# Cross-attention with a token branch: new load order, dense third keys and fold, key products inside the loop

## The edit

The loads of the small constants and the context go behind the fourth query block, Wk_ca behind the fifth, and the last chunk of x and `sel` behind Wv_ca. The high part of x is made on VectorE and that of Wq on ScalarE. TensorE gets filler products (`steady`) on a constant tile. Third keys, fold and third values are computed with the small operand as weights, 32 columns wide, in separate column groups, and brought back by products with small 0/1 matrices (`pick_k`, `pick_f`, `pick_v`). First keys move into round 0 of the loop. The maximum takes its scores per pair of tiles, two sets of 256 columns, with a lag of 2 rounds. Both value halves and two transposes of probabilities stand behind the loop.

```diff
@@ loads
             for k in range(KT):
                 sp.dma_start(xT[:, 0, k, :], xt_in[0, :, k, :]).then_inc(xq_in[k], 16)
-                sp.dma_start(wq_f[:, k, :], wq_in[k]).then_inc(xq_in[k], 16)
-                if k == 2:
-                    sp.dma_start(ctxT[:, :, :], ctxT_in).then_inc(wkca_s, 16)
-                    sp.dma_start(wkca[:, :, :], wkca_in).then_inc(wkca_s, 16)
+                sp.dma_start(wq_f[:, k, :], wq_in[k]).then_inc(wq_s[k], 16)
+                if k == 3:
                     for to, of in ((ident[:, :], ident_in), (masks[:, :], masks_in), (caq[:, :], caq_in), (wcaT[:, :, :], wcaT_in)):
                         sp.dma_start(to, of).then_inc(small_in, 16)
+                    sp.dma_start(ctxT[:, :, :], ctxT_in).then_inc(wkca_s, 16)
+            sp.dma_start(wkca[:, :, :], wkca_in).then_inc(wkca_s, 16)
             sp.dma_start(wqT[:, :, :], wqT_in).then_inc(wqT_s, 16)
             sp.dma_start(wk[:, :, :], wk_in).then_inc(wk_s, 16)
...
@@ TensorE ahead of the loop
+            def steady(n):
+                for _ in range(n):
+                    mul(PS[:, 7, :], warm[:, 0:P], warm[:, :], start=True, stop=True)
+            def token_keys():
+                pe.wait_ge(wkca_s, 32)
+                for f in range(2):
+                    for c in range(CT):
+                        last = mul(PS[c * SLOTS:(c + 1) * SLOTS, 5 + f, 0:HALF], ctxT[:, c, P - SLOTS:P], wkca[:, c, f * HALF:(f + 1) * HALF],
+                                   start=True, stop=True)
+                last.then_inc(ckp_ps, 1)
+            def token_keys_T():
...
+                for m in range(KT):
+                    last = mul(PS[:, 5, m * DW:(m + 1) * DW], part[0:TROWS, m * P:(m + 1) * P], pick_k[0:TROWS, :], start=True, stop=True)
+            def fold_Wq():
+                pe.wait_ge(ckb_made, 1)
+                pe.wait_ge(wqT_s, 16)
+                for j, f in [(j, f) for f in range(2) for j in range(R)] + [(R, 0), (R, 1)]:
+                    row = (j if j < R else f) * SLOTS
+                    last = mul(PS[row:row + SLOTS, 6 + f, 0:HALF], ckb[:, j, :], wqT[:, j, f * HALF:(f + 1) * HALF], start=(j < R),
+                               stop=(j == R or j != f), skip_group_check=True)
+            def fold_T():
...
+                for m in range(KT):
+                    last = mul(PS[:, 6, m * YW:(m + 1) * YW], part[:, m * P:(m + 1) * P], pick_f[:, :], start=True, stop=True)
...
-            for k in range(KT):
-                if k == 4:
-                    pe.wait_ge(small_in, SMALL)
-                    pe.wait_ge(as_made, 1)
-                    tokens_T(7).then_inc(aTm_ps, 1)
-                    key_part(0)
+            pe.wait_ge(warm_made, 1)
+            steady(10)
+            for k in range(KT - 1):
                 for n in range(3):
                     queries(k, n)
-                    if k == 4 and n == 0:
-                        key_part(1)
+            queries(4, 0)
+            token_keys()
+            queries(4, 1)
+            token_keys_T()
+            queries(4, 2)
+            pe.wait_ge(small_in, SMALL)
+            pe.wait_ge(as_made, 1)
+            tokens_T(7).then_inc(aTm_ps, 1)
+            pe.wait_ge(aTm_made, 1)
+            steady(5)
+            fold_Wq()
+            pe.wait_ge(fpd_made, 1)
+            steady(2)
+            fold_T()
@@ the loop and what follows, TensorE
-            def scores(d):
+            def scores(g):
...
+                for o in range(2):
+                    for r in range(R):
+                        rows = slice(r * SLOTS, (r + 1) * SLOTS)
+                        last = mul(PS[0:NQ, r, o * 2 * P:(o + 1) * 2 * P], aTm[rows, o, :], gT[rows, g * 2 * P:(g + 1) * 2 * P],
+                                   start=True, stop=True)
...
             def third_values(n):
...
+                    for c in range(CT):
+                        last = mul(PS[c * SLOTS:(c + 1) * SLOTS, 4, 0:HALF], ctxT[:, c, P - SLOTS:P], wvca[:, c, n * HALF:(n + 1) * HALF],
+                                   start=True, stop=True)
...
-            for g in range(PAIRS + LAG):
+            for g in range(PAIRS + 1):
                 if g >= LAG:
                     scores(g - LAG)
+                if FIRST_AT <= g < FIRST_AT + 3:
+                    third_values(g - FIRST_AT)
                 if g < PAIRS:
                     folded(g)
-                if 1 <= g <= PAIRS:
+                if g == 0:
+                    for n in range(2):
+                        key_part(n)
+                if g >= 1:
                     keys_T(g - 1)
-                for kind, n in EARLY.get(g, ()):
-                    steps[kind](n)
+                if g in EARLY:
+                    first_scores(EARLY[g])
+            first_scores(EARLY[PAIRS + 1])
+            scores(PAIRS - 1)
+            for f in range(2):
+                value_half(f)
             pe.wait_ge(ml_made, 1)
             tokens_T(0).then_inc(aTs_ps, 1)
-            value_half(1)
+            for n in range(2):
+                probs_T(n)
@@ second loop
-                if p > 1:
-                    sums_of(p - 2)
                 if p in LATE:
                     kind, n = LATE[p]
                     steps[kind](n)
+                if p >= 3 and p % 2 == 1:
+                    sums_of(p - 3)
+                    sums_of(p - 2)
```

More of the change, by code:

```diff
@@ L36 @@
 SLOTS = 32
+TROWS = CT * SLOTS
 PACK = 16
@@ L60 @@
 PIECE_AT = {p: n for n, p in enumerate(PIECES)}
[L61 to L72, removed]
+LAG = 2
+FIRST_AT = 4
+HALF_PIECES = len(PIECES) // 2
+EARLY = {g: g - 2 for g in range(2, PAIRS + 2)}
+LATE = {n: ("t", n + 2) for n in range(2 * RT - 2)}
+LATE.update({2 * RT + n: ("w", n) for n in range(4)})
+UNIT_BANK = {("k", 0): 5, ("k", 1): 0, ("v", 0): 5, ("v", 1): 4}
+UNIT_BANK.update({("b", n): bank for n, bank in enumerate((5, 5, 5, 5, 5, 5, 6, 7))})
+UNIT_BANK.update({("t", n): bank for n, bank in enumerate((5, 6, 5, 6, 7, 5, 6, 7))})
+VW_AT = 2 * RT + 4
 O_BANK = (6, 7, 2, 3, 0)
@@ L217, in build @@
         xq_in = [sem(f"xq_in{k}") for k in range(KT)]
+        wq_s = [sem(f"wq_in{k}") for k in range(KT)]
         small_in, wkca_s, wqT_s, sel_s = sem("small_in"), sem("wkca_in"), sem("wqT_in"), sem("sel_in")
@@ L336, in _ @@
             nc.gpsimd.memset(ybuf[:, :, :, YW], 1.0).then_inc(y_one, 1)
-            keys_rest()
+            keys_rest(0)
+            keys_rest(1)
+            pool.wait_ge(sel_s, 16)
+            nc.gpsimd.tensor_copy(sel[:, :], sel_f[:, :]).then_inc(sel_made, 1)
+            normed(0)
+            normed(1)
             third_values_rest()
-            normed(0)
             wout_hi(0)
             wout_hi(1)
-            normed(1)
             wout_hi(2)
@@ L360, in copy, with query_hi, keys_hi @@
                 return nc.scalar.activation(to, of, ACT.Copy)
+            act.wait_ge(one_made, 1)
+            nc.scalar.activation(spare[:, :], one[:, :], ACT.Exp)
             for k in range(KT):
-                act.wait_ge(xq_in[k], 32)
-                copy(x_hi[:, k, :], xT[:, 0, k, :]).then_inc(xwh_made, 1)
-                copy(wq_hi[:, k, :], wq_f[:, k, :]).then_inc(xwh_made, 1)
+                act.wait_ge(wq_s[k], 16)
+                copy(wq_hi[:, k, :], wq_f[:, k, :]).then_inc(wh_made, 1)
+            act.wait_ge(ckp_ps, 1)
+            copy(part[0:TROWS, 0:HALF], PS[0:TROWS, 5, 0:HALF]).then_inc(ckpa_made, 1)
+            def query_hi(m):
+                act.wait_ge(a_ps, m + 1)
+                copy(q_hi[:, m, :], PS[:, m, :]).then_inc(qh_made, 1)
+            for m in range(3):
+                query_hi(m)
+            act.wait_ge(fp_ps, 1)
+            copy(part[:, 0:HALF], PS[:, 6, 0:HALF]).then_inc(fpa_made, 1)
+            for m in range(3, KT):
+                query_hi(m)
+            def keys_hi(f):
+                act.wait_ge(kf_made, (3, KT)[f])
+                of = slice(f * HALF_PIECES, (f + 1) * HALF_PIECES)
+                copy(kT_hi[:, of, :], kT_f[:, of, :]).then_inc(kTh_made, 1)
             def key_part(n):
@@ L413, in second_exps @@
                 nc.scalar.activation(e[p % E_BUFS].rearrange("p (s n) -> p s n", s=SETS), ps, ACT.Exp, scale=SCALE).then_inc(e_made, 1)
-            steps = {"v": value_half, "b": exps}
-            act.wait_ge(kf_made, KT)
-            copy(kT_hi[:, :, :], kT_f[:, :, :]).then_inc(kTh_made, 1)
-            for g in range(PAIRS + LAG):
-                if 1 <= g <= PAIRS:
+            for g in range(PAIRS + 1):
+                if FIRST_AT <= g < FIRST_AT + 2:
+                    third_part(g - FIRST_AT)
+                if g >= 1:
                     keys_T(g - 1)
+                if g == PAIRS:
+                    exps(EARLY[PAIRS - 1])
+                if g == 1:
+                    keys_hi(0)
                 if g < PAIRS:
                     y(g)
-                if g == 4:
-                    third_values()
-                for kind, n in sorted(EARLY.get(g, ()), key=lambda unit: unit[0] != "v"):
```

(181 more changed lines are left out.)

87 lines of the change are left out of this document (48 added, 39 removed).

## The computation

```
B, S, H = 2, 2048, 640; 8 heads of 80; context: 124 rows + 4 tokens, 384 wide
enc, ca = ctx[:, :124], ctx[:, 124:]
query = x @ Wq                                   # all f32
hs = mha(query, enc @ Wk, enc @ Wv)
ca_q1 = einsum('btc,th->bch', ca, Wq_ca)[:, indices]   # 384 distinct rows
ca_hs1 = mha(ca_q1, x, x)
ca_hs2 = mha(ca_hs1 @ Wq, ca @ Wk_ca, ca @ Wv_ca)      # the third attention
out = (hs + ca_hs2) @ Wout + b_out + x
```

## Baseline

| what | value |
|---|---|
| measured time, median of 3 | 143.78 us |
| the profiled execution: its own time; span of its slowest core | 143.66 us; 142.1 us |
| spans of the 8 cores | 137.1 to 142.1 us |
| busy share PE, VectorE (DVE), ScalarE (ACT), GpSimd (POOL) | 88%, 42%, 35%, 25% |
| first TensorE idle, up to the first query product | 8.2 us |
| Wk: issued at 11.40 us, then on the chain for | 18.82 us |
| `fold_Wq` L656, 50 records | 6.3 us |
| third keys L647, 30 records | 4.2 us |
| key products L687, 30 records; six of them at full clock | 5.5 us; 0.75 us |
| WqT, from issue to landing | 16.5 us |
| first scores of one half tile on the chain, L800 | 1.20 us |
| granted clock of TensorE in 28 to 32, 32 to 36, 85 to 90, 90 to 95 us | 0.89, 0.68, 0.57, 0.74 |

### One profiled run, no edit

One profiled execution on the slowest core, in us unless ns is written; L12 is line 12 of the kernel. 1 busy time (PEld: TensorE's weight loads), 2 busy tenths in 40 slices (PEclk: granted clock), 3 DMA queues, 4 the chain that ended last, 5 costly groups with the idle time before them and its releaser, 6 DMA issues.

```text
span 142.1 us, 2797 instructions; the slowest of 8 cores (137.1 to 142.1 us)
## 1 busy us (share of the span) xinstructions
PE 125.2 (88%) x1028; PEld 105.5 (74%) x1028; DVE 60.1 (42%) x111; ACT 50.0 (35%) x126; POOL 35.1 (25%) x39
## 2 busy tenths in 40 slices
PE   0069999949999999999999855999999999999992
PEld 0057889749999989989988623777777554999991
DVE  0066126110416628387987958054500228504031
ACT  0463033001006636036556633475554635010000
POOL 4000300001000530001743953993000000394000
PEclk9999999986999999999999995599999999999999
DMA  3998999999501880282000000000000009300422
GB/s 69 247 296 277 315 330 333 318 320 364 210 23 18 249 294 0 47 324 97 0 5 0 0 0 0 0 5 0 0 5 2 0 7 337 130 0 0 184 98 86
DMA packets 4557, 17.73 MB, mean 125 GB/s; under 512 B 862, under 2 KB 1374, under 8 KB 3776
## 3 DMA queue, kind: packets, MB, share of 16 engines
q1 hardware_dynamic: 4544, 17.56, 37.5%
HBM read 16.25 MB, written 1.31 MB: 124 GB/s over the span
## 4 chain that ended last, share of the span: by engine, by line
PE 71%; DMA 13%; SPq 7%; DVE 4%; issue 2%; ACT 1%; DVEq 0%; ACTq 0%
DMA wk<-in_wk 13%; PE PS L719 13%; PE PS L893 13%; PE PS L847 5%; PE PS L834 5%; PE PS L857 4%; PE PS L800 4%; PE PS L687 4%; PE PS L755 4%; PE PS L810 3%; PE PS L656 3%; PE PS L668 3%; PE PS L781 3%; DVE mpart L523 2%; PE PS L766 2%
## 5 line engine op out<-in xcount | busy, mean ns | idle before, releaser
L719 PEld LDWEIGHTS PS<-fold,xT 128*128 128x128 f32 x160 | 18.4, 192 | 1.4 <-issue 1.4
L719 PE MATMUL PS<-fold,xT 128*128 128x56 f32 (+1 forms) x160 | 19.2, 276 | 0.0
L523 DVE TENSOR_REDUCE mpart<-PS 98x4 f32<-98x2048 f32 x8 | 18.2, 2273 | 1.5 <-PE PS L748 1.5
L668 PE MATMUL PS<-x_hi,wq_hi 128*128 128x512 f32 x25 | 9.8, 479 | 8.2 <-ACT wq_hi L360 8.2
L413 ACT ACTIVATE e<-PS 128x784 f32<-128x784 f32 x16 | 13.1, 825 | 7.3 <-PE PS L834 7.3
L403 ACT ACTIVATE ex<-PS,neg 128x124 f32<-128x124 f32 x32 | 11.3, 368 | 8.6 <-DVE neg L530 8.6
L355 POOL TENSOR_TENSOR xres<-xres,bias 128x640 f32<-128x640 f32 x4 | 6.2, 1576 | 25.9 <-DMA bias<-in_bias 25.9
L893 PE MATMUL PS<-wo_hi,oT_hi 128*128 128x320 f32 x40 | 12.5, 312 | 0.0
L893 PE MATMUL PS<-wo_lo,oT_hi 128*128 128x320 f32 x40 | 12.4, 309 | 0.0
L893 PE MATMUL PS<-wo_hi,oT_lo 128*128 128x320 f32 x40 | 12.4, 309 | 0.0
L668 PEld LDWEIGHTS PS<-x_hi,wq_hi 128*128 128x128 f32 x25 | 5.2, 217 | 8.9 <-issue 8.2
(11 more groups left out here) (108 smaller groups left out, 225.0 us busy)
## 6 DMA issues: line engine op xcount, KB each, us to landing
xT<-in_xt SPq DMA_DIRECT2D x3, 1280.0 KB, 22.2
wq_f<-in_wq SPq DMA_DIRECT2D x5, 320.0 KB, 7.5
wqT<-in_wqT SPq DMA_DIRECT2D x1, 1600.0 KB, 16.5
wo_f<-in_wout SPq DMA_DIRECT2D x1, 1600.0 KB, 6.7
xT<-in_xt SPq DMA_DIRECT2D x5, 256.0 KB, 6.4
xres<-in_xres SPq DMA_DIRECT2D x1, 1280.0 KB, 5.8
wkca<-in_wkca SPq DMA_DIRECT2D x1, 960.0 KB, 10.8
wk<-in_wk SPq DMA_DIRECT2D x1, 960.0 KB, 18.8
```

The source lines that it names most:

```text
L523: nc.vector.tensor_reduce(mpart[:, :, d // 2].rearrange("p (r o) -> p o r", o=2)[:, d % 2, :], PS[0:NQ, 0:R, :], AX.X, ALU.max)\
L668: last = mul(PS[:, m, :], w[:, k, m * P:(m + 1) * P], xx[:, k, :], start=(k == 0 and n == 0), stop=(k == KT - 1 and n == 2))
L719: last = mul(PS[:, 6 + g % 2, c0:c0 + len(hs) * GW], xT[:, n, j, at:at + P], fold[:, PIECE_AT[j, hs[0]]:PIECE_AT[j, hs[-1]] + 1, :].rearra ...
```

## Timing with the edit

The kernel now needs 13.6% more time.

The changed kernel takes 166.45 us (median of 4 runs, 163.23 to 171.12) against 143.75 us before (median of 4); the ratio is 1.1361, with a 95% interval of 1.1319 to 1.1403. The forecast was 131.5 us. The ratio is of fast runs alone; two of the four runs of the changed kernel took 169.53 and 171.12 us, with some cores at lower clocks still.

What follows compares the result with a forecast made beforehand. Where the change acts, TensorE was taken as bound first by a load, then by itself. Minus 9.2 plus 2 minus 4 minus 1.2, about 12.4 us saved, gave 131.5 us, range 128.0 to 136.5.

Steps and rivals of the forecast that it cites:

- The loop was to start near 35.3 us: Ahead of the loop: with denser products and earlier loads, the loop would start near 35.3 us, 9.2 us earlier.
- the ten fold products: Ahead of the loop: the dense fold, products side by side, would take about 1.6 us instead of 6.3 us.
- the third keys: Ahead of the loop, beside the query products: the dense third keys would add about 1.6 us.
- The loop was to grow by 2 us: In the loop: keys cost 3.75 us at full clock, dense third values save 1.8 us; plus 2 us.
- the stretch behind it: Behind the loop, first value product to keys' scores: about 5 us should do instead of about 9; minus 4 us.
- The 9 us counted for it: Behind the loop before the change: about 9 us, 3.4 us idle and 3.53 us a value half at low clock.
- The second loop: Last loop: two transposes gone from it would give 1.2 us.
- the tail: End of the kernel: unchanged.
- The prediction's strongest rival: New engine waits stall every round by over 1 us, holding the clock low through the loop: 145 us; chance of slower 0.04.

## Afterwards

### Why the prediction was wrong

The cause. The changed kernel runs at a lower clock, not with more work or more waits (1041 TensorE records instead of 1028, TensorE busy 95% of the span). In the traced run all eight cores go from a granted clock of 1.00 to 0.81 at 11 to 12 us, before the queries are done, and stay at or below it to the end; in that state the loop also drops to 0.50, on core 0 for 35 us in all. In 8 runs on two occasions all 32 pairs of cores had a mean clock under 0.83. Where a pair escapes, the same program is fast. That shows within a single run of the changed kernel without the ten filler products ahead of the queries: core 1, at a mean clock of 0.987, had a span of 133.4 us, core 7, at 0.760, one of 159.1 us. The same gap stands between a core of that kernel at 0.987 (132.6 us, on another chip) and one of the full change at 0.751 (158.4 us); here it is by stage, core 0 of each:

| stage | before | changed, no ten fillers, clock 0.987 | changed, clock 0.751 |
|---|---|---|---|
| start to the loop | 40.98 us | 34.95 us | 37.51 us |
| loop, to the keys' scores | 44.9 us | 47.9 us | 65.4 us |
| second loop, to the output products | 29.9 us | 27.6 us | 31.2 us |
| output, to the end of the span | 22.0 us | 22.1 us | 24.3 us |
| span | 137.8 us | 132.6 us | 158.4 us |

Two thirds of the 25.8 us between the last two columns (17.5 us) fell in the loop, where 0.50 comes on top of 0.81. The kernel before shows the price of the limit by itself: in the two of nine runs in which one pair of its cores had a mean clock of 0.80 to 0.82 it took 160 us instead of 140 to 146 us.

What brings the limit on. Two things in the change, of which one is found. The first is the ten filler products ahead of the queries: added to the kernel before, they raised it from 0 limited pairs of 52 to 4 of 20 on one chip (from none of 13 runs to 4 of 5); on another chip the changed kernel had 16 of 24 without them and 40 of 40 with them, with ones or zeros in their tile alike. Zeros rule out the values of the filler's tile as the reason. That the filler acts by giving the real products the full clock early is likely, not shown: on core 5 the first three groups of five took 1.42, 1.30 and 1.30 us with the ten and 2.47, 2.33 and 2.03 us without. The second is the rest of the change, and on that chip it counts for more: without the ten the changed kernel still took 162.55 us (160.71 to 172.68), against 168.51 with them (160.67 to 168.82) and 144.02 for the kernel before, which had 2 of 36 pairs limited. What else in the change makes for this is open: the unbroken query products, their earlier start and the rest of the new front were not tried apart on a chip that shows the limit. In the traces the limit came at 10 to 13 us with the ten and at 12 to 17 us (once at 89 to 90 us) without. The chip counts as well: on the first of the two neither kernel without filler showed the limit once, in 96 pairs; the full change was not run there.

This agrees in part with the Trainium skill, page "TensorE: Matmul & The Clock Gate", Part 1, which tells of a peak-current limiter that takes a die to 13/16 of the clock, about 0.81, once three of its cores run dense matmuls. The measured step is the same. Its scope differs: the page has the whole die slow down, while here cores 6 and 7 ran at 0.81 while cores 4 and 5 of the same die stayed at 1.00 or fell to 0.50 by themselves, until they too went to 0.81 at 90 us. And where on the page three cores of a die suffice, on one chip all eight ran the changed kernel without the ten in 11 runs and none was limited. The measurement decides.

Point by point:

- The loop was to start near 35.3 us, 9.2 us earlier. It started at 34.95 us at full clock and at 37.51 us in the changed kernel. The sizes of the side-by-side products were nearly right: the ten fold products took 2.12 us on the chain at 0.81 (forecast 1.6 us), the third keys 1.45 us (forecast 1.6). The gain was mis-sized: the 9.2 us were counted from the slowest core, which had waited 2.02 us for Wk and then run its keys at low clock (44.46 us); the other seven cores of the same run started their loops at 40.0 to 41.6 us (core 0 at 40.98), so that 6.0 us were to be had on core 0.
- The loop was to grow by 2 us, and the stretch behind it, where the maximum is completed, to shrink by 4. At full clock the loop up to the last scores grew by 2.6 us (39.1 to 41.7), nearly as forecast; its first key products ran at 0.50 (4.87 us instead of 3.75). The stretch behind did not shrink: from the last scores to the keys' scores core 0 took 5.9 us before and 6.2 us after. The 9 us counted for it were again the slowest core's, from an earlier point, with one value half (3.53 us) at half clock.
- The second loop was to save 1.2 us and the tail nothing. At full clock it was 2.3 us saved and 0.1 us lost.
- The step that failed, and that turned a gain into a loss, is the silent one beneath all of these: durations read mostly at the full clock were set into a kernel whose clock was assumed to stay. The runs showed 0.81 from about 12 us to the end and 0.50 for 35 us of the loop on core 0, worth 25.8 us on a core. The prediction's strongest rival did name a clock held low through the loop, but made waits among engines its cause and put it at 145 us. There were no such waits; TensorE was busy 95% of the span. The kernel before gave a hint that its clock was not safe, 0.57 and 0.74 at 85 to 95 us behind an idle stretch, but none of its traced cores showed 0.81.

That a core with its full clock came near the forecast time is in part luck. Without the ten fillers such a core ended at 132.6 us, and at 129.3 us with the small 0/1 products of the third values moved out of the loop as well. But against 137.8 us for core 0 before, the first is a gain of 5.2 us where 12.4 were forecast: of the missing 7.2 us, 3.2 lie ahead of the loop and 5.0 in and right behind it, and the second loop gave 1.1 back. And the changed kernel without the ten is no faster in time, as one core of eight is enough: 141.6 us against 141.65 us before on the chip where no pair was limited, since each of the 11 runs had a core with a mean clock under 0.95, and 162.55 us against 144.02 us on the other.

### What to carry to other kernels

On eight cores, a fuller TensorE is not free. When a change fills its idle time on all cores at once, reckon with a limited clock (0.81 here, more on one chip than on the other and not in every run), and look at the granted clock of every core before the waits. Filler products ahead of the first real ones brought the second query block forward by 0.7 us on core 0 and 3.1 us on core 5, and made the limit likelier: the kernel before went from 141.65 to 164.75 us with them; in the changed kernel, limited in most runs without them too, the medians were 162.55 without and 168.51 us with them, in ranges that overlap. And a loop of narrow products is a weak place: entered at full clock it can hold it, but in a limited kernel, or behind very thin products, it ran at half clock for 13 to 60 us at a stretch, fully busy, and the slowest of eight cores meets that nearly every time.

### What was not expected of the hardware

- The limit at 0.81 works on pairs of cores, and once on, the clock did not rise above it to the end of the kernel in any trace.
- The changed kernel without the ten fillers had 0 of 44 pairs limited on one chip and 16 of 24 on another; the kernel before 0 of 52 and 2 of 36.
- With the query products of the kernel before in one unbroken row its loop was entered at 0.50; on two cores of eight it stayed there for 60 us with TensorE busy in all of them, on the other six the clock came back after 23 to 34 us. "Busy" in the profile does not mean that the clock rises.
- Ten records of 4-column products, 1.3 us, with their masks, decide whether an unlimited core spends 13 us at half clock a few microseconds later: 30 of 88 cores had a mean under 0.95 with them in the loop, 0 of 18 without. The longer of these spans were near 140 us instead of 133.
- The same page of the Trainium skill, Part 1, says that all-ones and all-zero operands do not trip the limiter. No run here shows filler alone at work, but zeros in the filler did not keep the limit away (24 of 24 pairs), with real data in the products behind it.
